# A graph network: layer 2's residual product moved into the woven stage, roots on ScalarE, relations' sums eight positions behind the masks

### Which function is being tuned?

```python
h = relu(layernorm(x));  x = x + segment_sum((h @ W)[src] * edge_weight, dst) + b          # layer 0
h = relu(layernorm(x));  x = x + h + z_in[in_deg] + z_out[out_deg] + two gates + sum3d     # layer 1
h = relu(layernorm(x))                                                                     # h2
# layer 2
q, k, v = h @ wq + bq, h @ wk + bk, h @ wv + bv
attn = softmax over the edges of a node of (q[dst] . k[src] * scale + edge_weight * we + be)
out  = segment_sum(v[src] * attn, dst)
y    = layer_norm(h + out + (h @ ws + bs), g1, b1)
x    = x + layer_norm(y + gelu(y @ w_ff1 + b_ff1) @ w_ff2 + b_ff2, g2, b2)
h = relu(layernorm(x))                                                                     # h3
# layer 3: red = segment_sum(h[src] + relvectors[rel], dst); x = x + gru_cell(red, h)
```

### What does the change do?

1. The residual product `h @ ws` of layer 2 is no longer made in layer 2's stage from a stored turned copy of h2. It is made in the woven stage, with the identity added to `ws` (so that it holds h2 itself too), from the turned h2 that is there already, in PE's bank `p_q` after the query; ACT copies it out and SP stores it as rows. Layer 2's stage loads those rows in place of h2 and of the turned h2, and makes only the product with `wv`.
2. In the woven stage 1/sqrt(var + eps) is ACT's Sqrt with bias and DVE's reciprocal, in place of DVE's addition and POOL's power.
3. In the relations' stage DVE's sums follow eight positions behind the masks, not four, with 16 mask slots for 8; the node steps move back by 4 positions or by 8.

The diff, cut to its core:

```diff
 def sources_and_layers_0_1(env):
-    STAGE, ..., AVG1, EPS1 = 5, 7, 7, 8, 9, 10, 11, 10, 12, 12, 13, 14, 15
-    Z1, Z2, G1, G2, POW1, SHIFT1, NORM1, H1, X2, STAT2, AVG2, EPS2 = 14, 15, 16, 17, 18, 22, 23, 25, 26, 27, 28, 29
-    POW2, SHIFT2, NORM2, TURN_H, COPY_H, QK, QUERY = 32, 36, 37, 41, 42, 45, 47
-    LOAD_X, STORE, STORE_T = 0, 40, 44
+    STAGE, ..., AVG1, INV1 = 5, 7, 7, 8, 9, 10, 11, 10, 12, 12, 13, 14, 20
+    Z1, Z2, G1, G2, SQRT1, SHIFT1, NORM1, H1, X2, STAT2, AVG2, INV2 = 14, 15, 16, 17, 18, 22, 23, 25, 26, 27, 28, 34
+    SQRT2, SHIFT2, NORM2, TURN_H, COPY_H, QK, QUERY = 32, 36, 37, 41, 42, 45, 47
+    RES, COPY_R = 52, 54
+    LOAD_X, STORE, STORE_R = 0, 40, 56
...
     # SP
-                def store_turned(q, k, first):
+                def store_res(q, k, first):
                     b = ranked(q, SP_E)
-                    sp.wait_ge(S["h2_copied"], q + 1)
-                    sp.dma_start(rows_view(env["h2_turned"], b), turned_h[:]...).then_inc(h2t_stored, 16)
+                    sp.wait_ge(S["res_ready"], q + 1)
+                    sp.dma_start(rows_view(env["res_rows"], b), res[:]...).then_inc(res_stored, 16)
...
     # POOL
-                def root(m):
-                    def step(q, k, first):
-                        own_wait(gp, with_eps[m], q + 1)
-                        if not first:
-                            own_wait(gp, S["h1_ready" if m == 0 else "h2_ready"], q)
-                        nc.gpsimd.tensor_tensor(rstd[:, m, :], vare[:, m, :], half[:], ALU.pow).then_inc(rooted[m], 1)
-                    return step
-                woven(gp, (0, gather), nodes=[(POOL_LEAD + POW2, root(1)), (POOL_LEAD + POW1, root(0)), (POOL_LEAD + Z, gather_z)])
+                woven(gp, (0, gather), nodes=[(POOL_LEAD + Z, gather_z)])
...
     # PE
+                def h2_times_ws(q, k, first):
+                    if first:
+                        pe.wait_ge(S["ws_ready"], DC)
+                    pe.wait_ge(S["q_ready"], q + 1)
+                    for j in range(DC):
+                        last = nc.tensor.matmul(p_q[:, 0:D], turned_h[:, j, :], ws[:, j, :], start=j == 0, stop=j == DC - 1)
+                    last.then_inc(S["res_in"], 1)
...
     # ACT
+                def root(m):
+                    def step(q, k, first):
+                        ac.wait_ge(averaged[m], q + 1)
+                        if not first:
+                            ac.wait_ge(rooted[m], q)
+                        nc.scalar.activation(dev[:, m, :], mv[:, m, 1:2], ACT.Sqrt, bias=eps[:, 0:1]).then_inc(sqrt_ready[m], 1)
+                    return step
...
+                def copy_res(q, k, first):
+                    ac.wait_ge(S["res_in"], q + 1)
+                    if not first:
+                        ac.wait_ge(res_stored, q * 16)
+                    nc.scalar.activation(res[:], p_q[:, 0:D], ACT.Copy).then_inc(S["res_ready"], 1)
...
     # DVE
-                def add_eps(m):
+                def invert(m):
                     def step(q, k, first):
-                        ve.wait_ge(averaged[m], q + 1)
+                        ve.wait_ge(sqrt_ready[m], q + 1)
                         if not first:
-                            ve.wait_ge(rooted[m], q)
-                        nc.vector.tensor_scalar(vare[:, m, :], mv[:, m, 1:2], EPS, None, ALU.add).then_inc(with_eps[m], 1)
+                            ve.wait_ge(S["h1_ready" if m == 0 else "h2_ready"], q)
+                        nc.vector.reciprocal(rstd[:, m, :], dev[:, m, :]).then_inc(rooted[m], 1)
                     return step
...
 def layer_2(env):
     # SP: load_turned_h2 is gone, and load_h2 reads res_rows
     # PE
-                    pe.wait_ge(h2t_in[k], g * 16 + 16)
-                    for n, (t, w) in enumerate(((turned[:, k % 2], wv), (hin_t[:, k], ws))):
-                        for j in range(DC):
-                            last = nc.tensor.matmul(p_o[k % 2], t[:, j, :], w[:, j, :],
-                                                    start=n + j == 0, stop=n + j == DC)
+                    for j in range(DC):
+                        last = nc.tensor.matmul(p_o[k % 2], turned[:, k % 2, j, :], wv[:, j, :], start=j == 0, stop=j == DC - 1)
                     last.then_inc(S["projected"], 1)
...
 def relations_and_layer_3(env):
-    R, H = SLOT, UNROLL
-    LAG = 4
+    R, H = SLOT, SLOT
+    LAG = 8
...
-    STAGE, TURN, COPY, RZ, N, SIGMOID, CAND, TANH, STATE = 3, 5, 6, 7, 12, 13, 15, 17, 19
+    STAGE, TURN, COPY, RZ, N, SIGMOID, CAND, TANH, STATE = 7, 9, 10, 11, 16, 17, 23, 25, 27
...
-                for _ in range(26):
+                for _ in range(56):
                     ve.nop().then_inc(filled, 1)
```

More of the change, by code:

```diff
@@ L220, in build @@
         env["dloc_rows"] = dram("dloc_rows", (TABLE, P))
-        env["h2_turned"] = dram("h2_turned", (NODES_PAD, D))
+        env["res_rows"] = dram("res_rows", (NODES_PAD, D))
         env["h3_rows"] = dram("h3_rows", (NODES_PAD, D))
@@ L819, in sources_and_layers_0_1 @@
     SCALE = float(D) ** -0.5
-    STAGE, DEGREE, TURN, COPY, TIMES_W, ATTR, GATE, Z, X1, SIG, STAT1, AVG1, EPS1 = 5, 7, 7, 8, 9, 10, 11, 10, 12, 12, 13, 14, 15
-    Z1, Z2, G1, G2, POW1, SHIFT1, NORM1, H1, X2, STAT2, AVG2, EPS2 = 14, 15, 16, 17, 18, 22, 23, 25, 26, 27, 28, 29
-    POW2, SHIFT2, NORM2, TURN_H, COPY_H, QK, QUERY = 32, 36, 37, 41, 42, 45, 47
-    LOAD_X, STORE, STORE_T = 0, 40, 44
+    STAGE, DEGREE, TURN, COPY, TIMES_W, ATTR, GATE, Z, X1, SIG, STAT1, AVG1, INV1 = 5, 7, 7, 8, 9, 10, 11, 10, 12, 12, 13, 14, 20
+    Z1, Z2, G1, G2, SQRT1, SHIFT1, NORM1, H1, X2, STAT2, AVG2, INV2 = 14, 15, 16, 17, 18, 22, 23, 25, 26, 27, 28, 34
+    SQRT2, SHIFT2, NORM2, TURN_H, COPY_H, QK, QUERY = 32, 36, 37, 41, 42, 45, 47
+    RES, COPY_R = 52, 54
+    LOAD_X, STORE, STORE_R = 0, 40, 56
     APART = -(-(TURN_H - TURN) // SLOT)
@@ L837, in sources_and_layers_0_1 @@
         w0 = sb(ctx, "w0", [P, DC, D])
+        ws = sb(ctx, "n_ws", [P, DC, D])
         wsum = sb(ctx, "wsum", [P, D])
@@ L864, in sources_and_layers_0_1 @@
         turned_h = sb(ctx, "turned_h", [P, DC, P])
-        half = sb(ctx, "n_half", [P, 1])
-        st, mv, vare, rstd, nmr = (sb(ctx, "n_" + n, [P, 2, w]) for n, w in
-                                   (("st", 6), ("mv", 2), ("vare", 1), ("rstd", 1), ("nmr", 1)))
+        res = sb(ctx, "n_res", [P, D])
+        eps = sb(ctx, "n_eps", [P, 1])
+        st, mv, dev, rstd, nmr = (sb(ctx, "n_" + n, [P, 2, w]) for n, w in
+                                   (("st", 6), ("mv", 2), ("dev", 1), ("rstd", 1), ("nmr", 1)))
         sums = [ps(ctx, f"s_sums{k}", [P, 512]) for k in range(BANKS)]
@@ L881, in sources_and_layers_0_1 @@
                  "z_added", "gate_added1", "terms_ready", "h1_ready", "h1_added", "x2_ready", "h2_ready", "h2_turned",
-                 "h2_copied", "h2_qk", "q_ready", "z_in")
+                 "h2_copied", "h2_qk", "q_ready", "z_in", "res_in", "res_ready", "ws_ready")
         S = {n: sem("n_" + n) for n in names}
-        stated, averaged, with_eps, rooted, scaled = ([sem(f"n_{n}{m}") for m in range(2)]
-                                                      for n in ("stated", "averaged", "with_eps", "rooted", "scaled"))
+        stated, averaged, sqrt_ready, rooted, scaled = ([sem(f"n_{n}{m}") for m in range(2)]
+                                                        for n in ("stated", "averaged", "sqrt_ready", "rooted", "scaled"))
         x_in = [sem(f"n_x_in{k}") for k in range(2)]
         x2_stored = [sem(f"x2_stored{k}") for k in range(2)]
-        h2_stored, h2t_stored = sem("n_h2_stored"), sem("n_h2t_stored")
-        LOADS = 14
+        h2_stored, res_stored = sem("n_h2_stored"), sem("n_res_stored")
+        LOADS = 15
         def line(name):
@@ L935, in load_weights @@
                     for t, a in ((wq, kchunks(A["L2_gnn_wq"])), (wk, kchunks(A["L2_gnn_wk"])),
-                                 (w0, kchunks(A["L0_gnn_weight"]))):
+                                 (w0, kchunks(A["L0_gnn_weight"])), (ws, kchunks(A["L2_gnn_ws"]))):
                         sp.dma_start(t[:], a).then_inc(S["loaded"], 16)
@@ L964, in store @@
                     sp.dma_start(rows_view(env["h2_rows"], b), h2[:].rearrange("p (a d) -> p a d", a=1)).then_inc(h2_stored, 16)
-                def store_turned(q, k, first):
+                def store_res(q, k, first):
                     b = ranked(q, SP_E)
-                    sp.wait_ge(S["h2_copied"], q + 1)
-                    sp.dma_start(rows_view(env["h2_turned"], b), turned_h[:].rearrange("p j n -> p (j n)").rearrange("p (a d) -> p a d", a=1)
-                                 ).then_inc(h2t_stored, 16)
+                    sp.wait_ge(S["res_ready"], q + 1)
+                    sp.dma_start(rows_view(env["res_rows"], b), res[:].rearrange("p (a d) -> p a d", a=1)).then_inc(res_stored, 16)
                 woven(sp, (0, load_records), once={R: [load_weights], R + 8: [load_gates]}, begin=load_firsts,
```

(46 more changed lines are left out.)

### What does the profiler show before the change?

How to read it: one execution, slowest core, us unless ns; L and a number is a source line. 1 busy time by engine, 2 the same in 40 slices (tenths; PEclk the granted TensorE clock), 3 DMA queues, 4 the chain that set the end, 5 groups by cost and what they waited for, 6 DMA issues and landing times. The chain is left out here.

```text
span 5087.5 us, 98592 instructions
## 1 busy us (share of the span) xinstructions
PE 3295.4 (65%) x15612; PEld 2516.7 (49%) x15613; DVE 3649.1 (72%) x12722; ACT 1454.0 (29%) x5078; POOL 3625.4 (71%) x4000
## 2 busy tenths in 40 slices
PE   0000210003777777777699999999896888888887
PEld 0000200002565666665488888888795455555554
DVE  9998930005888888888688888888677666666665
ACT  2000000000011111111388888888564111111111
POOL 3777876756777777777577777777477777677764
PEclk9999999999999999999799999999998888888887
DMA  4333235464556555555455555555323333333332
GB/s 122 101 103 90 83 93 96 109 184 124 161 165 165 164 164 164 165 164 165 114 154 153 153 152 153 152 153 152 91 90 92 110 111 106 105 107 104 107 105 76
DMA packets 505174, 651.54 MB, mean 128 GB/s; under 512 B 86113, under 2 KB 381294, under 8 KB 504944
## 3 DMA queue, kind: packets, MB, share of 16 engines
q0 software_dynamic: 150160, 395.04, 27.4%
q1 hardware_dynamic: 354913, 255.45, 18.8%
HBM read 550.09 MB, written 100.06 MB: 128 GB/s over the span
## 5 line engine op out<-in xcount | busy, mean ns | idle before, releaser
L462 POOL DMA_INDIRECT src_records<-rec,pos_slot x784 | 808.8, 1032 | 346.4 <-issue 240.9
L2005 POOL DMA_INDIRECT r_row<-h_rows,r_idx x832 | 807.5, 971 | 319.4 <-PE r_p_s L2046 161.2
L1398 POOL DMA_INDIRECT a_row<-h_rows,a_idx x832 | 789.8, 949 | 293.7 <-issue 183.9
L983 POOL DMA_INDIRECT s_row<-h_rows,s_rec x832 | 815.1, 980 | 250.0 <-issue 226.2
L1018 PE MATMUL s_sums<-s_row,s_hotw 128*128 128x256 f32 x1664 | 597.2, 444 | 365.7 <-DVE s_hotw L1203 236.4
L2046 PE MATMUL r_p_s<-r_row,r_hot 128*128 128x272 f32 x1664 | 636.2, 502 | 216.9 <-DVE r_row L2182 179.4
L1481 PE MATMUL a_p_q<-nodes,a_hotT 128*128 x1664 | 570.9, 425 | 84.7 <-issue 82.8
L2046 PEld LDWEIGHTS r_p_s<-r_row,r_hot 128*128 128x128 f32 x1664 | 363.9, 236 | 499.9 <-DVE r_row L2182 214.2
L1018 PEld LDWEIGHTS s_sums<-s_row,s_hotw 128*128 128x128 f32 x1664 | 288.2, 211 | 478.5 <-DVE s_hotw L1203 246.4
L1211 DVE TENSOR_TENSOR nodes<-nodes,s_sums 128x385 f32 x832 | 456.8, 549 | 85.9 <-PE s_sums L1019 76.6
L1504 PE MATMUL a_p_s<-a_row,a_masked 128*128 128x257 f32 x1664 | 498.7, 381 | 1.3 <-ACT a_masked L1454 0.5
(11 more groups left out here) (315 smaller groups left out, 7168.7 us busy)
## 6 DMA issues: line engine op xcount, KB each, us to landing
s_rec<-src_records SPq DMA_DIRECT2D x832, 66.0 KB, 2.0
a_locs<-dloc_rows SPq DMA_DIRECT2D x208, 256.0 KB
rec<-in_edge_attr SPq DMA_DIRECT2D x98, 448.0 KB
s_row<-h_rows,s_rec POOLq DMA_INDIRECT x832, 2.9
a_row<-h_rows,a_idx POOLq DMA_INDIRECT x832, 3.6
r_row<-h_rows,r_idx POOLq DMA_INDIRECT x832, 2.8
src_records<-rec,pos_slot POOLq DMA_INDIRECT x784
x_rows<-X SPq DMA_DIRECT2D x1, 6272.0 KB
```

Source lines behind the costliest of these rows:

```text
L462: gp.indirect_dma_start(out=src_records, out_offset=bass.IndirectOffsetOnAxis(ap=pos_slot[:, k:k + 1], axis=0), in_=rec[:, k, :], in_offse ...
L983: gp.indirect_dma_start(out=row[:, k % R, :], out_offset=None, in_=env["h0_rows"], in_offset=bass.IndirectOffsetOnAxis(ap=rec[:, k % R, DS ...
L1398: gp.indirect_dma_start(out=row[:, k, 0:D], out_offset=None, in_=env["h2_rows"], in_offset=bass.IndirectOffsetOnAxis(ap=idx[:, k:k + 1], a ...
L2005: gp.indirect_dma_start(out=row[:, k % R, 0:D], out_offset=None, in_=env["h3_rows"], in_offset=bass.IndirectOffsetOnAxis(ap=idx[:, k:k + 1 ...
```

### How fast was the old version?

| | before |
|---|---|
| median of 3 runs | 5084.47 us (5073.98 to 5084.99) |
| the profiled execution | 5089.5 us |
| its span in the trace | 5087.5 us |
| PE / DVE / ACT / POOL busy | 65% / 72% / 29% / 71% |

### Did it help?

Change in run time: -1.9%.

The kernel after takes 4985.59 us (median of 8 runs, 4982.15 to 4988.08), against 5082.02 us for the kernel before (8 runs, 5073.98 to 5085.32). The ratio is 0.981 with a 95% interval of 0.9799 to 0.9821. The span of its profiled execution is 4979.8 us, against 5087.5 us.

The account below looks back on a forecast made before the run. POOL was taken to bound the woven stage and layer 2, and PE to hold up POOL in the relations' stage. Savings of 48 - 5 + 8 + 45 = 96 us gave 4990 us, 4950 to 5040 in 8 of 10 cases.

Parts of the forecast that it names:

- POOL's powers: Woven stage: 98 powers of 614 ns leave POOL, each worth about 0.5 us: 45 to 50 us, 48 in the sum.
- the added product: Woven stage: the residual product costs PE some 0.8 us a block, where PE was busy 698 of 900 us.
- The stage's tail: End of the woven stage: a product, a copy and a later store give about 5 us back.
- Layer 2: 8 us forecast: Layer 2: removing the `e_ws` product frees PE and uncovers POOL at the same pace; 8 us, not 40.
- Relations: 45 us forecast: Relations' stage: with masks eight ahead, PE restarts about 0.5 us earlier each time, some 1 us a block, 45 us.
- upper bound of 75 us: Relations' stage: a gather costs 1.37 us, against 1.27 us without waits for PE; at most 75 us to be had.
- The strongest rival of the forecast: Woven: DVE waits for ACT's root, holding back masks; relations: mask waits become sum waits; 5100 us; slower had chance 0.04.

### Why was the prediction right?

The forecast was 4990 us (4950 to 5040) and 96 us to be gained; measured were 4985.59 us and a median lower by 96.4 us. The mechanisms held in the woven stage and in layer 2, and in the relations' stage as far as the runs can tell. That the sums agree to half a microsecond is luck: by the two traces the woven stage gave 11.5 us more than was put down for it. (The spans of the two traces differ by 107.7 us and not by 96.4 us, since the profiled execution was 7.5 us above the median before and 3.8 us below it after.)

**The main cause is POOL's powers.** The forecast said that POOL, the engine that issues the gathers, sets the woven stage's pace, that 98 powers of 614 ns leave it, and that each is worth 0.5 us and not 0.6, since it partly fills a gap between gathers: 45 to 50 us. All of that held. With the roots moved alone, the kernel took 5029.2 us beside 5080.4 us before, which is 51 of the 96 us, and the stage's gathers took 1187.0 us instead of 1240.3 us. With 98 powers of no use put back on POOL in the kernel after, the gathers went from 1180.8 to 1229.8 us, 49.0 us or 0.50 us each, though nobody waits for their results. So it is POOL's own time that counts, and not a shorter chain of the normalisation. The two table loads of 1283 ns per block that Sqrt brings to ACT cost nothing that can be seen, because ACT has room: 268 us busy of 900 in the kernel after.

**The woven stage gave 59.5 us, and 48 had been put down.** The residual product moved alone made its gathers 7.8 us shorter (1232.5 us), with a mean gather of 972 ns for 982 ns. A like step, of 6.2 us, lies between the kernel with the roots moved alone (1187.0 us) and the kernel after (1180.8 us). The forecast put the added product at 0.8 us of PE a block and at no cost, and had no gain for it. In the trace it takes 38.6 us for 37 blocks, 1.04 us each, and indeed costs nothing. The gain is in the gathers' own duration, 10 ns for each of 832; the runs don't show why they got shorter.

**The stage's tail** was put at 5 us more, and measured 6.4 us: 40.9 to 47.3 us. The roots alone bring 3.2 us of it, the residual product alone 1.8 us.

**Layer 2: 8 us forecast, 9.2 us measured.** The forecast said that PE's full load there misleads, since POOL was just as full, and that removing a product of 31.8 us in 180 would uncover POOL at nearly the same pace. The residual product moved alone took this stretch from 300.0 to 291.0 us. POOL adds the bias once a block, and the starts of this addition give the pace. Over 30 blocks of the second and last third a block took 5.83 us before and 5.80 us after, so the pace did stay; 8.4 of the 9.2 us were saved over the first third of the blocks, which took 60.3 us in place of 68.7 us. That POOL sets the pace once the product is gone is shown by the opposite: with POOL's addition of the bias left out as well (0.73 us a block), the stretch fell to 264.1 us, and PE was busy 159.34 of 160 us. Two reservations belong to this. That POOL's busy and idle time made up the whole 180 us, as the forecast argued, is true of every engine in every stretch; what carries the argument is that only 8.0 us of this idle time were waits for another engine. And the figure of 8 us had no working behind it, and its measured partner is no firmer: in the kernel with the roots alone, with layer 2 as before, the stretch took 294.2 us at 5.68 us a block, with DVE waiting for PE's product 31 times of 31. Against that trace the product is worth 3 us, against the other 9 us.

**Relations: 45 us forecast, 42.6 us measured** (39.7 in the gathers, 2.9 in the tail). Two other kernels have this stage as before, and their gathers took 1123.6 and 1121.5 us, not 1125.1 us, so 39 to 43 us is what the traces support. The forecast was that PE restarts about 0.5 us earlier when a mask is ready before the bank is free, about 1 us a block. (Its upper bound of 75 us comes out at 83 us by its own rates, 1.37 less 1.27 us for 832 gathers.) Between two kernels that load block numbers eight at a time, and differ in this stage in the distance, and in the slots and the positions of the node steps that go with it, the gathers took 1125.1 us at four and 1087.2 us at eight. PE's first product behind the candidate, in the kernel before:

```profile
4501.16 0.42 DVE L2205 TENSOR_TENSOR g_cand<-g_cand,g_p_n 128x256 f32<-128x256 f32 x1
4502.09 0.44 DVE L2190 TENSOR_TENSOR sums<-sums,r_p_s 128x272 f32 x1 [0.51 <-issue]
4502.45 0.28 DVE L2178 TENSOR_SCALAR r_hot<-iota,dloc 128x128 f32<-128x128 f32 x1
4502.65 0.23 DVE L2182 TENSOR_SCALAR r_row<-iota,dtyp 128x16 f32<-128x16 f32 x1
```
```profile
4503.11 1.14 PE L2046 MATMUL r_p_s<-r_row,r_hot 128*128 128x272 f32 x2 [2.45 <-DVE r_row L2182]
```

And in the kernel after:

```profile
4464.67 0.42 DVE L2214 TENSOR_TENSOR g_cand<-g_cand,g_p_n 128x256 f32<-128x256 f32 x1
4465.01 0.43 DVE L2199 TENSOR_TENSOR sums<-sums,r_p_s 128x272 f32 x1
4465.36 0.36 DVE L2187 TENSOR_SCALAR r_hot<-iota,dloc 128x128 f32<-128x128 f32 x1
```
```profile
4465.59 1.83 PE L2055 MATMUL r_p_s<-r_row,r_hot 128*128 128x272 f32 x5 [1.42 <-DVE sums L2199]
```

Before, PE starts 0.58 us after the sum's end, when two masks have followed it; after, 0.15 us after the sum's end, while the masks are still being made. The other 0.5 us between the two is the load of block numbers, which stood between the candidate and the sum and does not any more. It is worth little at this distance: with the numbers loaded eight at a time at a distance of eight, DVE stood idle 0.61 us in front of this sum again and PE 2.20 us, and the gathers took 1087.2 us in place of 1085.4 us.

**What the forecast did not see in this stage.** First, the clock: PE's granted clock was 0.84 before and 0.96 after, and by the books the whole gain is there. PE's busy time per tile fell from 739.8/637 = 1.16 to 706.8/648 = 1.09 us, and its idle time per tile rose from 0.22 to 0.24 us. The clock by itself does not bring the gain. With the distance back at four and spare transposes in PE's wait, the clock rose from 0.84 to 0.94 and the gathers' stretch fell by 11.7 us only, from 1158.3 to 1146.6 us (13.0 us by the medians). And at a distance of eight a clock of 0.93 in place of 0.96, with the numbers loaded eight at a time, came with 1.8 us more. But no run has a distance of eight at the lower clock, so how much of the gain needs both is not shown. Going from four to eight, with the slots left at 16, took 72.9 us off. Second, the slots: 16 of them at a distance of four, with a load of 16 numbers, make the stage slower than before, 1158.3 against 1125.1 us. The trace shows 1.53 us for the load of 16 numbers behind the candidate, for 0.51 us with 8, and that is the likely reason; the load was not changed by itself at this distance. At eight, loading 8 or 16 numbers at a time came out 1.8 us apart.

The strongest rival of the forecast, DVE held up by ACT's root and waits that only change their name, did not happen. In the woven stage DVE has no wait for ACT in the kernel after, from 1300 to 2200 us. In the relations' stage PE's waits did change their name, from masks to sums, and grew in total, from 140.2 us in 80 waits to 157.8 us in 100; but they became shorter each, 1.75 and 1.58 us, and POOL's waits for PE fell from 142.9 us in 641 gathers to 84.9 us in 659.

What stays open: why layer 2 took 294.2 us in one trace and 300.0 us in another with the same code, why moving the residual product makes the woven stage's gathers shorter, and how much of the 37.9 us between the two distances is the masks' lead, and how much the clock that rises with it.

### What carries over to other kernels?

Before costing a change by the busiest engine, add up busy time and own gaps of each engine in that stage, and leave out the idle time that another engine ended (with it, every sum fills the stretch). An engine that fills the stretch even so sets the pace, whatever its busy share says, and two can be full at once, as PE and POOL were in layer 2. A small instruction is worth taking off such an engine (98 powers gave 49 us), and several can move to an engine with room even if they bring it 100 us of new work. Where one engine makes two things that another waits for, issue the one that can be early (a mask) well ahead of the one that can't (a sum), as the distance of eight did here (1125.1 us to 1087.2 us). Look at register loads where the other engine stands still, too, but don't expect much once the distance is large: at eight, such a load cost 1.8 us in the whole stage.

### What was not expected of the hardware?

- PE's granted clock goes between its two levels (1.2 and 2.4 GHz) with its waits. A mean of 0.84 means that in the relations' stage before some 32% of the time was at the lower one, (1 - 0.84)/0.5; after, 8%. Four stretches of 3 us of the kernel before (the columns are those of the busy times above):

```profile
4497.00:4500.00 3.00, 3.00 (x13) 2.09 (x12) 0.00 (x0) 0.00 (x0) 2.11 (x3) 1.00 0.36 107
4500.00:4503.00 3.00, 0.67 (x3) 0.21 (x2) 2.18 (x7) 0.42 (x1) 1.89 (x2) 1.00 0.29 87
4503.00:4506.00 3.00, 2.89 (x7) 2.21 (x8) 2.93 (x12) 0.53 (x2) 0.97 (x1) 0.54 0.16 44
4506.00:4509.00 3.00, 2.24 (x10) 1.17 (x9) 2.86 (x12) 0.00 (x0) 2.23 (x3) 0.89 0.36 95
```

  PE is busy throughout, then stands still for 2.45 us behind the candidate, and the work that follows begins at the lower level (0.54). In the kernel after the same wait is 1.42 us, and the work behind it runs at the upper level:

```profile
4464.00:4467.00 3.00, 1.58 (x6) 0.68 (x5) 2.93 (x12) 0.42 (x1) 2.31 (x3) 1.00 0.40 123
```
- The clock was worth little here, where PE waits for another engine. The Trainium skill, "TensorE: Matmul & The Clock Gate", under "Terms", puts the penalty at the throttled time times the share of the clock that is lost. By that rule the rise from 0.84 to 0.94 over some 910 us would be an estimated 90 us; the gathers of the stage became 11.7 us shorter. Where a page and a measurement differ, the measurement decides.
- 1.53 us pass on DVE where 16 block numbers are loaded into registers, 0.51 us for 8, both right behind the candidate. Such a load shows only as idle time put down to "issue".
- A power of POOL on a tile of 128x1 takes 0.60 us busy and, between gathers, costs 0.50 us.
